# Two expert layers computed in two halves of the tokens, interleaved with the layers around them

**Trace summary.** The page is one execution under the profiler, slowest core; times in us unless marked ns, Lnnn a source line. Parts: engine busy times, 40 slices in busy tenths (PEclk is TensorE's granted clock), DMA queues, the critical chain, the costliest instruction groups (busy, mean ns, idle before and its releaser), DMA issues.

```text
span 3324.0 us, 45261 instructions
## 1 busy us (share of the span) xinstructions
PE 1557.1 (47%) x12104; PEld 997.0 (30%) x12104; DVE 1454.7 (44%) x4847; ACT 886.5 (27%) x1554; POOL 1304.6 (39%) x1626
## 2 busy tenths in 40 slices
PE   4774000277652333710005766222223647989875
PEld 3553000255531111610004544100002333454543
DVE  4558444121224555764431222244421446666645
ACT  3641000122321222100002322121568113343432
POOL 1002777633337775157774333577710020000000
PEclk9975555577875555655557888655555556989985
DMA  8801111498972111011127989321100000000000
GB/s 245 324 14 33 58 58 58 136 280 266 290 221 52 52 52 36 26 46 59 58 70 223 288 279 288 102 52 53 52 15 2 1 0 1 2 1 1 2 1 25
DMA packets 242591, 317.45 MB, mean 96 GB/s; under 512 B 51536, under 2 KB 168224, under 8 KB 242336
## 3 DMA queue, kind: packets, MB, share of 16 engines
q0 software_dynamic: 59392, 142.17, 14.6%
q1 hardware_dynamic: 152112, 117.40, 11.6%
q10 hardware_dynamic: 30992, 56.64, 4.5%
HBM read 193.89 MB, written 137.36 MB: 100 GB/s over the span
## 4 chain that ended last, share of the span: by engine, by line
PE 27%; POOL 22%; issue 14%; DVE 11%; ACT 10%; DMA 8%; SPq 7%; DVEq 1%; POOLq 0%; ACTq 0%
POOL slot_rows L1808 14%; POOL arena L1731 7%; DMA arena<-expert_blocks 7%; ACT arena L970 5%; SPq L1839 3%; SPq L1843 3%; PE psum L447 3%; PE psum L1956 2%; PE psum L1947 2%; PE psum L1366 2%; DVE X L1717 2%; PE psum L1347 1%; PE psum L431 1%; PE psum L426 1%; ACT arena L1229 1%
## 5 line engine op out<-in xcount | busy, mean ns | idle before, releaser
L1808 POOL DMA_INDIRECT slot_rows<-arena,SLOTS_NOW x512 | 493.6, 964 | 207.9 <-issue 181.0
L1731 POOL DMA_INDIRECT arena<-slot_results,SLOTS_NOW x512 | 491.0, 959 | 176.9 <-issue 173.2
L1690 DVE COPY arena<-psum 128x512 f32<-128x512 f32 x208 | 143.7, 692 | 612.2 <-PE psum L1956 612.2
L168 POOL TENSOR_SCALAR rstd<-mv 128x4 f32<-128x4 f32 x48 | 9.3, 193 | 927.8 <-DVE mv L576 927.3
L1762 ACT ACTIVATE arena<-psum 128x512 f32<-128x512 f32 x208 | 124.2, 597 | 928.7 <-PE psum L1937 923.1
L1931 PE MATMUL psum<-arena,w_other_tokens 128*128 x64 | 20.2, 315 | 533.6 <-DVE arena L1655 533.6
L1947 PE MATMUL psum<-arena 128*64 128x128 f32 x1664 | 168.3, 332 | 194.4 <-DMA arena<-expert_blocks 185.4
L1843 POOL DMA_DIRECT2D arena<-expert_blocks x208 | 113.6, 546 | 367.8 <-issue 361.9
L601 PE MATMUL psum<-ident,XN 128*128 128x128 f32 x256 | 59.0, 374 | 408.6 <-DVE XN L589 408.6
L1937 PE MATMUL psum<-ident,arena 128*128 128x128 f32 x832 | 163.9, 329 | 101.3 <-DMA arena<-slot_rows 101.1
L1717 DVE SCALAR_TENSOR_TENSOR X<-arena,W,X 128x128 f32 (+1 forms) x512 | 180.3, 352 | 27.9 <-DMA arena<-slot_results,SLOTS_NOW 11.8
(11 more groups left out here) (233 smaller groups left out, 3588.0 us busy)
## 6 DMA issues: line engine op xcount, KB each, us to landing
arena<-expert_blocks SPq DMA_DIRECT2D x624, 96.0 KB, 3.8
arena<-slot_rows POOLq DMA_DIRECT2D x208, 256.0 KB, 4.7
slot_results<-arena ACTq DMA_DIRECT2D x208, 256.0 KB, 4.1
slot_rows<-zeros SPq DMA_DIRECT2D x1, 26624.0 KB, 90.0
arena<-expert_blocks POOLq DMA_DIRECT2D x208, 96.0 KB, 3.8
slot_rows<-arena,SLOTS_NOW POOLq DMA_INDIRECT x512, 2.2
arena<-slot_results,SLOTS_NOW POOLq DMA_INDIRECT x512, 2.5
expert_blocks<-in_expert_w SPq DMA_DIRECT2D x1, 7680.0 KB, 26.5
```

Source lines behind the costliest of these rows:

```text
L1690: dve.tensor_copy(YSB[:, p].rearrange("p (c h) d -> p h c d", h=2), psum[:, first:first + 2, 0:256].rearrange("p h (c d) -> p h c d", c=2) ...
L1731: pool.indirect_dma_start(out=GATHERED[:, j, k], out_offset=None, in_=slot_results, in_offset=bass.IndirectOffsetOnAxis(ap=SLOTS_NOW[:, j, ...
L1808: pool.indirect_dma_start(out=slot_rows, out_offset=bass.IndirectOffsetOnAxis(ap=SLOTS_NOW[:, j, k:k + 1], axis=0), in_=XNS[:, j], in_offs ...
```

**Starting point.**

| what | us |
|---|---|
| median of 3 runs (lowest, highest) | 3322.53 (3311.49, 3323.06) |
| the profiled execution | 3325.67 |
| its span | 3324.0 |
| PE busy | 1557.1 (47%) |
| VectorE busy | 1454.7 (44%) |
| GpSimd busy | 1304.6 (39%) |
| scatter, L1808, 512 issues | 493.6, mean 964 ns |
| gather, L1731, 512 issues | 491.0, mean 959 ns |

**Task.**

```python
logits = x @ router_w.T + expert_bias[None, :]
probs = jax.nn.sigmoid(logits)
top_w, top_idx = jax.lax.top_k(probs, TOP_K)          # TOP_K = 8, NUM_EXPERTS = 160
...
h1 = jax.nn.silu(jnp.einsum('th,eih->eti', x, w_gate))   # 128 -> 64
h1w = h1 * combine.T[:, :, None]
routed = jnp.einsum('eti,ehi->th', h1w, w_down)          # 64 -> 128
shared = jax.nn.silu(x @ w_gate_shared.T) @ w_down_shared.T
```

**Change tried.** Each expert layer is split into two halves of 16 tiles (8 sequences), each with its own slot list, row buffer and result buffer in DRAM. A half has 288 slot tiles, 72 groups, so a layer has 144 groups. GpSimd scatters half 0, scatters half 1, gathers half 0, gathers half 1. The matrix engine starts half 0's experts when both halves are routed and placed; half 0's gather and sums run during half 1's experts, half 1's gather during the following layer. In between, the gated layer is cut after six of eight steps: then half 0 of the second expert layer is routed, the last two steps of the gated layer and half 1's routing follow, with the placing of half 0 between their operations. There is no barrier after the gated layer. Normalised rows and slot numbers now stay in SBUF, so the copies to and from DRAM and the small copies of slot numbers are gone; the inner loops over steps are unrolled. The loads of rows move from GpSimd's queue to ScalarE's, and all four weight tiles of a group are issued by SyncE (before: three by SyncE, one by GpSimd). The deviations of a half's 16 tiles are made in one go, with ScalarE's square root.

```diff
-        SLOT_TILES = -(-(TOK * TOPK // P + NE) // 8) * 8
+        HALVES = 2
+        HTILES = TILES // HALVES
+        HSTEPS = STEPS // HALVES
         GROUP = 4
+        UNROLL = 4
+        SLOT_TILES = -(-(TOK * TOPK // HALVES // P + NE) // (GROUP * UNROLL)) * GROUP * UNROLL
         GROUPS = SLOT_TILES // GROUP
...
+        slot_rows = [nc.dram_tensor(f"slot_rows{h}", (SLOT_TILES * P, D), F32).ap() for h in range(HALVES)]
+        slot_results = [nc.dram_tensor(f"slot_results{h}", (SLOT_TILES * P, D), F32).ap() for h in range(HALVES)]
...
+        def place(dve, run, t):
+            j = t % TPI
+            dve.wait_ge(s_a.sem, s_a.at(run, t))
+            dve.scalar_tensor_tensor(SLOTM[:, j], psum[:, 7, 0:NE], 1.0, MASK[:, t, :], ALU.add, ALU.mult).then_inc(s_slotm.sem, 1)
+            dve.wait_ge(s_slotm.sem, s_slotm.at(run, t))
...
+            dve.tensor_tensor(SLOTS[:, t, :], SLOT[:, j], IN_TILE[:, j], ALU.bitwise_or).then_inc(s_idx.sem, 1)
...
+        def sum_rows(dve, t, run):
+            j, i = t % TPI, t // TPI
+            dve.wait_ge(s_w.sem, s_w.at(run, t))
+            dve.wait_ge(g_rows[j].sem, g_rows[j].at(run, i))
+            for k in range(TOPK):
+                if k:
+                    dve.wait_ge(g_sum.sem, g_sum.at(run, t, k))
+                dve.scalar_tensor_tensor(X[:, t, :], GATHERED[:, j, k], WEIGHTS[:, t, k:k + 1], X[:, t, :], ALU.mult, ALU.add).then_inc(g_sum.sem, 1)
...
+        def dispatch(pool, run, h):
+            for t in range(HTILES * h, HTILES * h + HTILES):
+                pool.wait_ge(e_xn.sem, e_xn.at(run, t // TPI))
+                pool.wait_ge(s_idx.sem, s_idx.at(run, t))
+                stand(pool)
                 for k in range(TOPK):
...
+                    pool.indirect_dma_start(out=slot_rows[h], out_offset=bass.IndirectOffsetOnAxis(ap=SLOTS[:, t, k:k + 1], axis=0),
+                                            in_=XNH[:, t], in_offset=None).then_inc(d_rows[h][t % TPI].sem, 16)
...
+        def gather(pool, run, h):
+            for p in range(UNROLL):
+                pool.wait_ge(c_st[p].sem, c_st[p].end(HALVES * run + h))
+            for t in range(HTILES * h, HTILES * h + HTILES):
+                pool.wait_ge(g_sum.sem, g_sum.at(run, t - TPI))
+                stand(pool)
+                for k in range(TOPK):
+                    pool.indirect_dma_start(out=GATHERED[:, t % TPI, k], out_offset=None, in_=slot_results[h],
+                                            in_offset=bass.IndirectOffsetOnAxis(ap=SLOTS[:, t, k:k + 1], axis=0)).then_inc(g_rows[t % TPI].sem, 16)
...
+            def load(g):
+                if hr or g >= UNROLL:
+                    act.wait_ge(c_tr.sem, c_tr.at(hr, 0, g - UNROLL + 1))
+                act.dma_start(XSB[:, g % UNROLL], rows_of_group(slot_rows[h], g)).then_inc(c_ld[g % UNROLL].sem, 16)
...
+        def experts_sync(sp, run, h):
+            hr = HALVES * run + h
+            def weights_of(g, p):
+                _, experts = nc.values_load_multi_w_load_instructions(
+                    EXPERT[0:1, h, bass.ds(g * UNROLL + p, 1), :], engines=[sp.engine], min_val=0, max_val=NE - 1,
+                    skip_runtime_bounds_check_because="EXPERT counts at most NE experts and is clamped to NE - 1 where it is made")
+                for q, e in zip(range(GROUP), experts):
+                    sp.dma_start(EWB[:, p, q], expert_blocks[bass.ds(e * P, P), :]).then_inc(c_ew[p].sem, 16)
+            sp.wait_ge(o_expert.sem, o_expert.at(run, h))
             for p in range(UNROLL):
...
+                if hr:
+                    sp.wait_ge(c_y.sem, c_y.at(hr - 1, GSTEPS - 1, p + 1))
+                stand(sp)
+                weights_of(0, p)
             with sp.Fori(0, GSTEPS - 1) as g:
                 for p in range(UNROLL):
...
+                    sp.wait_ge(c_y.sem, c_y.at(hr, g, p + 1))
                     stand(sp)
...
+                    weights_of(g + 1, p)
...
+            for i in range(STEPS - 2):
+                step(i, [TILES // 2 + 2 * i], [TILES // 2 + 2 * i + 1])
+            step(STEPS - 2, [TILES - 4, TILES - 3], [TILES - 2, TILES - 1])
+            step(STEPS - 1, [], [])
...
+        GLRU_AHEAD = 6
...
+        def middle_vector(dve):
+            for h in range(HALVES):
+                route_half(dve, 0, h, nothing)
+                slots(dve, 0, h)
+                for t in range(HTILES * h, HTILES * h + HTILES):
+                    place(dve, 0, t)
+            for run in range(HALVES):
+                for g in range(GROUPS):
+                    results_out(dve, run, 0, g)
+                for g in range(GROUPS):
+                    results_out(dve, run, 1, g)
+                    if g % 4 == 1 and 0 <= g // 4 - 1 < HTILES:
+                        sum_rows(dve, g // 4 - 1, run)
+                if run:
+                    break
+                def sums(i):
+                    def one(k):
+                        if k < 2:
+                            sum_rows(dve, HTILES + 2 * i + k, 0)
+                    return one
+                glru_front(dve, 0, 0)
+                for i in range(GLRU_AHEAD):
+                    glru_vector(dve, i, 0, i < GLRU_AHEAD - 1, sums(i))
+                route_half(dve, 1, 0, lambda i: sum_rows(dve, HTILES + 2 * GLRU_AHEAD + i, 0))
+                slots(dve, 1, 0)
+                for t in range(TPI):
+                    place(dve, 1, t)
+                glru_front(dve, GLRU_AHEAD, 0)
+                for i in range(GLRU_AHEAD, STEPS):
+                    glru_vector(dve, i, 0, i < STEPS - 1, lambda k: place(dve, 1, TPI + 3 * (i - GLRU_AHEAD) + k))
+                route_half(dve, 1, 1, lambda i: place(dve, 1, TPI + 3 * (STEPS - GLRU_AHEAD) + i - HSTEPS))
+                for t in range(TPI + 3 * (STEPS - GLRU_AHEAD) + HSTEPS, HTILES):
+                    place(dve, 1, t)
+                slots(dve, 1, 1)
+                for t in range(HTILES, TILES):
+                    place(dve, 1, t)
...
+        def middle_gpsimd(pool):
+            pool.wait_ge(cleared, 16 * HALVES)
+            for run in range(2):
+                for h in range(HALVES):
+                    dispatch(pool, run, h)
+                for h in range(HALVES):
+                    gather(pool, run, h)
+        def middle_tensor(pe):
+            def experts(run):
+                pe.wait_ge(e_x.sem, e_x.at(run, STEPS - 1))
+                pe.wait_ge(o_expert.sem, o_expert.at(run, 1))
+                pe.wait_ge(s_slotm.sem, s_slotm.at(run, TILES - 1))
+                for h in range(HALVES):
+                    experts_tensor(pe, run, h)
+                pe.wait_ge(c_ysb.sem, c_ysb.end(HALVES * run + 1))
...
```

More of the change, by code:

```diff
@@ L87, in program @@
         GATHER_AT = ARENA - TPI * 8 * D
+        GLRU_AT = GATHER_AT - 7 * W
         arena = sb("arena", [P, ARENA])
@@ L557, in front_run @@
         def front_run(layer):
-            return layer
+            return sum(k != "moe" for k in LAYERS[:layer])
         f_link = signal("f_link", 7)
@@ L632, in program @@
         g_x = signal("g_x")
[L634 to L728, removed]
@@ new lines, in program, with glru_front, glru_vector @@
+        GLRU = front_run(2)
+        def glru_front(dve, i, run):
+            summed(dve, TPI * i + TPI - 1, run)
+            front_stats(dve, i, GLRU)
+            invert(dve, i, GLRU)
+            front_scale(dve, i, GLRU)
+        def glru_vector(dve, i, run, ahead, between):
+            link = Order(g_link, 0, i)
+            dve.wait_ge(g_beta.sem, g_beta.at(0, i))
+            dve.tensor_tensor(BETA, psum[:, 2, :], BETA, ALU.mult).then_inc(link.sem, link.one())
+            dve.wait_ge(link.sem, link.so_far())
+            dve.wait_ge(g_y.sem, g_y.before(0, i))
+            stand(dve)
+            for b in range(2):
+                s = slice(SEQ * b, SEQ * b + SEQ)
+                dve.tensor_tensor_scan(HX[:, s], KEEP[:, s], BETA[:, s], 0.0, ALU.mult, ALU.add).then_inc(g_hx.sem, 1)
+            between(0)
+            dve.wait_ge(g_rms.sem, g_rms.at(0, i))
+            dve.reciprocal(RMS, RMS).then_inc(link.sem, link.one())
+            dve.wait_ge(link.sem, link.so_far())
+            dve.scalar_tensor_tensor(HN, HX, ffn_w[:, 0:1], RMS, ALU.mult, ALU.mult).then_inc(g_hn.sem, 1)
+            between(1)
+            dve.wait_ge(g_sig.sem, g_sig.at(0, i))
+            dve.tensor_tensor(GATE, psum[:, 4, :], GATE, ALU.mult).then_inc(link.sem, link.one())
+            dve.wait_ge(link.sem, link.so_far())
+            dve.tensor_tensor(GATE, psum[:, 5, :], GATE, ALU.mult).then_inc(g_gate.sem, 1)
+            between(2)
+            if ahead:
+                glru_front(dve, i + 1, run)
+            dve.wait_ge(g_y.sem, g_y.at(0, i))
+            xs = X[:, TPI * i:TPI * i + TPI, :].rearrange("p t d -> p (t d)")
+            dve.tensor_tensor(xs, psum[:, 6, :], xs, ALU.add).then_inc(link.sem, link.one())
+            dve.wait_ge(link.sem, link.so_far())
+            link.close()
@@ new lines, in glru_tensor @@
```

(205 more changed lines are left out.)

448 lines of the change are left out of this document (158 added, 290 removed).

**Predicted.** GpSimd was taken to bound scatter and gather, the DMA engines the experts. 3322 - 160 - 305 - 115 + 412 = 3154 us, plus a little for waits at the seams, gave 3165 us, range 3060 to 3290.

**After the run.** The kernel now needs 11.6% less time.

The changed kernel takes 2936.56 us (median of 8 runs, 2931.89 to 2939.93) and the kernel before 3322.80 us (8 runs, 3311.49 to 3332.18). The ratio is 0.8841, with a 95% interval of 0.8825 to 0.8856. The profiled execution has a span of 2932.0 us against 3324.0. GpSimd's scatter and gather take as much of its time as before; only their places changed.

What follows compares the result with a forecast made beforehand.

Steps and rivals of the forecast that it cites:

- Scatter and gather set the time: Around the expert layers: GpSimd's scatter and gather each cost 10.1 us a tile, 323 us; the change hides most of it.
- The 40 extra groups a layer: In the experts: 144 groups a layer for 104, at 3.8 us a group 547 us a layer, 206 us more, twice.
- SyncE's issues: In the experts: three weight tiles a group take SyncE 2.6 us, so four should take about 3.5 us.
- the company of scatter and gather: In the experts: scatter or gather share the DMA engines, part of the 3.8 us taken for a group.
- The limit of the experts: In the kernel before, the experts are bound by the DMA engines, 0.89 busy: 3.3 us a group, about 341 us a layer.
- The start of the first experts: First layer: routing, offsets and placing of both halves take about 270 us where routing and scatter took 431, gaining 160 us.
- Between the expert layers: From the first experts' end to the second's start, 781 us become about 476, gaining 305 us.
- State-space layer: After the second experts: the fifth step comes after about 122 us, not 237, gaining 115 us; later steps keep their time.
- The way to slower: In the experts: weight issue or later-landing weights stretch a group to 4.6 us, kernel near 3400 us; slower had chance 0.09.
- The new queues: In the experts: SyncE issuing four weight tiles a group counts as added work, about 3.5 us where three take 2.6.
- seams: Where stages meet: a little added for waits, taking the sum of 3154 us to the predicted 3165 us.

**Why the prediction was right in direction and too small.**

The main cause of the measured 386 us is that GpSimd's scatter and gather, 10.1 us a tile and four times 323 us in all, run beside other work where they ran with the experts idle or set the next layer's pace. With the first experts made to wait for both scatters the kernel took 3176.2 us instead of 2936.6; with all gathers put behind the experts 3159.5; with both 3409.1, slower than the 3317.8 of the kernel before. With the first half's scatter held back until the second half was placed, it took 3262.6.

Point by point:

- **Scatter and gather set the time: right.** The changed kernel spends as long in them, 985 us busy in both traces, and the time that it gains lies at the three places named: the start of the first experts (194 us), the stretch between the two expert layers (359 us) and the first half of the state-space layer (123 us).
- **The 40 extra groups a layer: right in kind, but the price of a group failed.** The prediction took 3.8 us a group, 547 us a layer, 206 us more than before. The experts lasted 468 and 478 us, 134 and 151 us more than before. That is 3.25 and 3.32 us a group, where the kernel before took 3.21 and 3.14. This term alone holds 127 of the 235 us by which the forecast gain fell short. It had two parts.
- **First part, SyncE's issues: 3.5 us a group were foreseen, 2.9 measured.** That SyncE largely sets the pace of a group was right; the size was not. It was scaled from one turn of SyncE in which reading three expert numbers took 1.40 us, while the 208 such reads have a median of 1.03. And a read of four numbers is not longer but shorter: its median is 0.42 us in the changed kernel. By the trace's records of SyncE's queue, a turn with four issues averages 2.93 and 2.94 us in the two layers of the changed kernel, and a turn with three issues 2.92 and 2.91 in the kernel before. So the fourth issue cost nothing. SyncE began 86 of the 288 turns by waiting for TensorE; the others followed one another without a pause. One turn in the chain of the changed kernel, which had waited for TensorE and took 3.18 us with the loop's end (start, duration, what; L1803 reads the numbers, L1807 issues):

```profile
539.32 0.02 SPq L161
...
539.49 0.53 SPq L1803
...
540.19 0.33 SPq L1807
...
540.72 0.33 SPq L1807
...
541.24 0.33 SPq L1807
...
541.77 0.34 SPq L1807
...
542.50 0.02 SPq L161
```

- **Second part, the company of scatter and gather: 0.3 us a group were foreseen, about 0.2 measured.** With both overlaps of the experts undone (the kernel of 3409.1 us) the 144 groups took 444 us in each layer, 3.08 a group; beside scatter and gather they took 468 and 478. So the company costs 24 to 34 us a layer. SyncE's turns stay as long (2.93 and 2.92 us without company); its waits between them grow, by the same records, from 20 and 23 us a layer to 44 and 55. The Trainium skill, page "DMA: Bandwidth & Descriptors", section "Issuing engines are not separate DMA queues", says that transfers of all issuing engines run on the same 16 DMA engines and interleave. The trace agrees: their busy share rises from 0.94 to 1.00 when the gather joins the experts.
- **The limit of the experts: wrong in part.** The prediction put them down to the DMA engines, 0.89 busy. In the kernel of 3409.1 us these were 0.90 to 0.92 busy during the experts, and SyncE's turns of 2.9 us made up most of a group's 3.08. In the changed kernel the DMA engines moved 296 GB/s with GpSimd idle and 319 with the gather beside the experts, so there was some room.
- **The start of the first experts: mechanism right, 34 us too little.** Routing and placing both halves was taken as 270 us and took about 239 by the same count (from 204 to 443 us); VectorE's placing is the last work in the chain before the experts, as the prediction had it. By their second products the experts began 194 us earlier, not 160.
- **Between the expert layers: mechanism right, 54 us too little.** 476 us were foreseen where 436 were measured, and the stretch before was 795, not 781, by the products' own starts. The six gated steps, freed from the gather, took 155 us and not 175: one every 23.9 us, where four gathered tiles of 10.1 us had spaced them before. The offsets, first placing and last two gated steps took about 78 us and not 95.
- **State-space layer: right.** 115 us foreseen, 123 measured. The later steps kept their time: the rest behind the fifth projection is 987 us after and 989 before.
- **The way to slower did not come about.** It needed 4.6 us a group; the stretch beside the gather showed 3.35.
- **The new queues were booked as a cost and are a small gain.** In the kernel before, loading the rows from ScalarE's queue and issuing all weights on SyncE brought the time to 0.9936 of what it was (0.9916 to 0.9956). The Trainium skill, page "DMA: Bandwidth & Descriptors", section "SWDGE vs HWDGE vs iDMA", would send plain transfers to SyncE or ScalarE and irregular ones to GpSimd; this run agrees by 20 us.

In sum, 127 us from the experts, 34 from the start, 54 between the layers, 8 in the state-space layer and the 11 added for seams make 234, of the 235 us between the forecast gain and that of the spans. All errors had the same sign, each term too cautious, so they added up.

**What to carry to other kernels.**

When one engine's serial issue work stands before and behind a stage bound by something else, cutting the data in halves can hide that work even at the price of 38% more work in the stage: here 285 us paid for 676 us. Price an added issue by the mean turn of the engine that issues it, over many turns and with all parts of the turn: here the single turn that was scaled up gave 3.5 us, and the mean came out at 2.9. And see whether the shared engines are full (0.90 to 0.94 busy without company here) before charging much for sharing. To know which overlap pays, undo each alone with an added wait and look whether the costs add.

**What the runs showed of the hardware that was not expected.**

SyncE reads four expert numbers into registers faster than three, one instruction each time. In the kernel before, the 208 reads of three lasted 0.67 to 1.72 us, median 1.03. Reads of four lasted 0.30 to 1.20 us, median 0.51, in the kernel before with the rows loaded from ScalarE's queue and all weights issued by SyncE, and 0.29 to 1.26 us, median 0.42, in the changed kernel.

What GpSimd does beside them is not the reason. The first four reads of each layer fall into the scatter, where GpSimd does the same with either set of queues; there they lasted 0.67 to 0.90 us for three numbers and 0.30 to 0.52 us for four. In the changed kernel the reads are as short beside the scatter (mean 0.55 us) or the gather (0.49) as with GpSimd idle (0.47). Whether the count itself matters, or where the numbers lie, was not tried.
